# Token statistics reach all partitions through memory instead of through products with ones

**Profile.** One profiled execution on the slowest core, in us unless ns is written; L12 is line 12 of the kernel. 1 busy time (PEld: TensorE's weight loads), 2 busy tenths in 40 slices (PEclk: granted clock), 3 DMA queues, 4 the chain that ended last, 5 costly groups with the idle time before them and its releaser, 6 DMA issues.

```text
span 1718.4 us, 31695 instructions; the slowest of 8 cores (1713.0 to 1718.4 us)
## 1 busy us (share of the span) xinstructions
PE 1685.4 (98%) x7996; PEld 783.1 (46%) x7996; DVE 1291.1 (75%) x1815; ACT 919.2 (53%) x1429; POOL 1033.4 (60%) x847
## 2 busy tenths in 40 slices
PE   7999999999999999999999999999999999999998
PEld 3444444444444444444444444444445444444443
DVE  4979998878667997777776777767766877777676
ACT  2466686665554564445444778887445333333333
POOL 0446676776455796555455777777655655555555
PEclk9999999999999999999999999999999999999999
DMA  9247754455436332123227434343215543432213
GB/s 280 83 150 213 214 183 149 158 185 174 144 113 192 119 127 69 50 86 106 88 69 205 125 108 131 108 140 90 69 50 164 173 138 126 142 103 76 85 64 99
DMA packets 112109, 221.13 MB, mean 129 GB/s; under 512 B 14144, under 2 KB 21312, under 8 KB 111936
## 3 DMA queue, kind: packets, MB, share of 16 engines
q1 hardware_dynamic: 111936, 219.11, 40.8%
HBM read 155.10 MB, written 63.96 MB: 127 GB/s over the span
## 4 chain that ended last, share of the span: by engine, by line
PE 88%; DVE 5%; issue 2%; DMA 2%; ACT 1%; POOL 1%; SPq 1%; DVEq 0%; ACTq 0%; POOLq 0%
PE PB L691 12%; PE PB L682 12%; PE PB L683 12%; PE PB L693 12%; PE PB L800 10%; PE PB L781 10%; PE PB L763 9%; PE PB L750 9%; DMA XT<-xT 1%; DMA WS<-wqk 1%; DVE ACQ L1177 1%; DVE COL L1227 1%; DVE XN L1203 1%; DVE YP L1244 1%; PE PB L620 0%
## 5 line engine op out<-in xcount | busy, mean ns | idle before, releaser
L1470 POOL TENSOR_TENSOR ACC<-ACC,TMP 128x512 f32<-128x512 f32 x510 | 655.6, 1287 | 512.9 <-ACT TMP L926 490.1
L1244 DVE SCALAR_TENSOR_TENSOR YP<-PB,CST,YP 128x512 f32<-128x512 f32 x896 | 670.2, 748 | 202.5 <-PE PB L683 157.8
L926 ACT ACTIVATE TMP<-PB,CST 128x512 f32<-128x512 f32 x494 | 338.4, 685 | 624.5 <-PE PB L693 620.6
L1261 DVE SCALAR_TENSOR_TENSOR ACC<-PB,CST,ACC 128x512 f32<-128x512 f32 x514 | 383.7, 747 | 169.2 <-PE PB L693 151.5
L691 PE MATMUL PB<-Y,Q 128*128 128x512 bf16 x1024 | 388.0, 379 | 6.2 <-DVE YP L1244 6.1
L682 PE MATMUL PB<-H,Q 128*128 128x512 bf16 x1024 | 388.1, 379 | 0.1
L683 PE MATMUL PB<-H,Q 128*128 128x512 bf16 x1024 | 388.1, 379 | 0.0
L693 PE MATMUL PB<-Y,Q 128*128 128x512 bf16 x1024 | 388.1, 379 | 0.0
L800 PE MATMUL PB<-PP,VT 128*128 128x512 bf16 (+2 forms) x960 | 263.5, 347 | 0.0
L763 PE MATMUL PB<-XC,BT 128*128 128x512 bf16 (+3 forms) x960 | 260.7, 347 | 1.6 <-DVE BT L1268 1.6
L781 PE MATMUL PB<-WV,XC 128*128 128x512 bf16 x768 | 247.2, 379 | 0.0
(11 more groups left out here) (107 smaller groups left out, 1271.5 us busy)
## 6 DMA issues: line engine op xcount, KB each, us to landing
Q<-hq SPq DMA_DIRECT2D x192, 256.0 KB, 2.9
QST<-q SPq DMA_DIRECT2D x64, 512.0 KB, 5.4
hq<-Q SPq DMA_DIRECT2D x64, 256.0 KB, 2.7
XNAT<-x SPq DMA_DIRECT2D x16, 512.0 KB, 8.4
hS<-SOUT SPq DMA_DIRECT2D x28, 256.0 KB, 2.3
SIN<-hS SPq DMA_DIRECT2D x28, 256.0 KB, 3.0
hP<-PST SPq DMA_DIRECT2D x28, 256.0 KB, 3.1
PP<-hP SPq DMA_DIRECT2D x28, 256.0 KB, 4.2
```

What stands on the lines that cost most here:

```text
L926: scalar.activation(TMP[u % 4][:], PB[ffn_bank(n)][:], AF.Identity, scale=sc).then_inc(a_f2, 1)
L1244: vector.scalar_tensor_tensor(YP[K % 2][:], PB[ffn_bank(n)][:], S1[:, k * 8 + g:k * 8 + g + 1], YP[K % 2][:], ALU.mult, ALU.add).then_inc( ...
L1261: vector.scalar_tensor_tensor(ACC[:, g, :], PB[ffn_bank(n)][:], sc, ACC[:, g, :], ALU.mult, ALU.add).then_inc(v_f2, 1)
L1470: gpsimd.tensor_tensor(ACC[:, g, :], ACC[:, g, :], TMP[u % 4][:], ALU.add).then_inc(g_acc, 1)
```

**Old kernel.**

| what | value |
|---|---|
| time, median of 2 runs | 1747.6 us (1740.04 to 1755.16) |
| profiled execution, its own time | 1719.99 us |
| its span, slowest core | 1718.4 us |
| TensorE busy | 1685.4 us, 98% |
| VectorE, ScalarE, GpSimd busy | 1291.1, 919.2, 1033.4 us |
| DMA, share of 16 engines; rate | 40.8%; 129 GB/s |
| chain that ended last | TensorE 88%, VectorE 5%, DMA 2% |
| granted TensorE clock, the 8 cores | 0.996 to 0.998 |

**Computes.**

```python
xn = _layernorm(x)                        # x: 8 x 2048 x 1024, f32
# attention on xn; softmax over the whole causal score matrix of a sequence
q = xn @ Wq + bq; k = xn @ Wk + bk; v = xn @ Wv + bv
scores = where(causal, q @ k.T / 32, -1e30)
e = exp(scores - max(scores)); attn = (e / sum(e)) @ v
# feed-forward with a second layer norm and dequantized weights, on xn
h = (xn - mean(xn)) * rsqrt(var(xn) + 1e-5) * gamma + beta
y = silu(h @ w1 + b1)                     # 1024 -> 4096
ffn = xn + 0.5 * (y @ w2 + b2)            # 4096 -> 1024
out = x + attn + ffn
```

**Modification.** Groups R of chunks 2 to 0, with their diagonal products and copies, are taken out. In their place SyncE stores the three columns of MR of a chunk to memory (each element 4 bytes, in token order), and loads the 3 x 512 values on all 128 partitions into ROWS (768 KB written in SBUF). Chunk 3 keeps its products. Attention begins at slot 9 instead of slot 0, and its pace behind slot 700 gets a second goal, the end of output chunk 0 at slot 1540. Slots of the normalizing of chunks 2 to 0 become constants near the former ones. The loads of the probabilities use a ring of 8 semaphores instead of 16.

```diff
     if _J == 3:
-        GROUPS += [("R", 2, _r) for _r in range(3)]
     for _i in range(ND):
         GROUPS.append(("B", _J, _i))
...
-        if (_J, _c) == (1, 1):
-            GROUPS += [("R", 0, _r) for _r in range(3)]
-    if _J == 3:
-        GROUPS += [("R", 1, _r) for _r in range(3)]
...
-ASTART = 0
+ASTART = 9
 AMID = 700
+AO1 = 1540
 AEND = 2040
...
-            goal += (total - goal) * min(1.0, (n + 1 - AMID) / (AEND - AMID))
+            goal += (first - goal) * min(1.0, (n + 1 - AMID) / (AO1 - AMID))
+            goal += (total - first) * min(1.0, max(0, n + 1 - AO1) / (AEND - AO1))
...
-    PROD[_p] = (0, gend("R", 2, 2) + 3 + 19 * _r, gend("R", 1, 2) + 4 + 25 * _r, gend("R", 0, 2) + 4 + 14 * _r)[_q]
+    PROD[_p] = (0, 12 + 19 * _r, 173 + 25 * _r, 530 + 15 * _r)[_q]
...
+    last = max(t for t, name, i in dve if name == "st")
+    for c in (1, 0):
+        sp.append((last + 1, "rwst", c))
+        sp.append((PROD[15] + 13 if c == 1 else 517, "rwld", c))
...
-            w.wait_ge(a_row, n_row(c, 2))
+            if c == 3:
+                w.wait_ge(a_row, 3)
+            else:
+                w.wait_ge(d_rld, 16 * (3 - c))
...
         n_lo(15)
-        dg(2)
...
+        def rwst(c):
+
+            w.wait_ge(v_st, 30 if c == 2 else 45)
+            for r in range(3):
+                sync.dma_start(out=hR_h[c, r].rearrange("(t p) -> p t", p=128), in_=MR[:, r, 4 * c:4 * c + 4],
+                               allow_slow_non_contiguous=True).then_inc(d_rst, 16)
+
+        def rwld(c):
+            w.wait_ge(d_rst, 48 if c == 2 else 144)
+            if c == 2:
+                w.wait_ge(p_n, 16)
...
+            sync.dma_start(out=ROWS[c][:], in_=hR_h[c].partition_broadcast(128)).then_inc(d_rld, 16)
...
         xnst(7)
+        rwst(2)
+        rwld(2)
```

More of the change, by code:

```diff
@@ L93, in group_cost @@
         return [0.5] * ND
-    if kind == "R":
-        return [4.0]
     if kind in ("X", "Z"):
@@ L115, in plan_attention @@
     total = sum(w for _, w in costs)
+    first = sum(w for q, w in costs if q <= GIDX["O", 0, 7])
     per_slot = [0] * NSLOT
@@ L233, in timetable @@
         t = GEND[q] + 2
[L234 to L237, removed]
+        if kind == "B":
             extra.append((t + 2, "blo", (a, b)))
@@ L283, in timetable @@
             act.append((t, "rbev", 0))
-        elif kind == "R":
-            act.append((t, "rowev", (a, b)))
         elif kind == "B":
@@ L310, in timetable @@
             else:
+                if a == 1:
+                    ld = max(ld, SLOT2[3 * NF - 1, b] + 8)
                 sp.append((ld, "hfld", u))
@@ L385, in build_nc @@
     hP_h = dram("hP", [NSG, 128, 2, CW], BF16, "Internal")
+    hR_h = dram("hR", [3, 3, CW], F32, "Internal")
     _rsv = nc.alloc_sbuf_tensor("arena_reserve", [128, 212800], mybir.dt.uint8)
@@ L518, in build_nc @@
     d_acc, d_out, d_sst = ring("d_acc", ND), ring("d_out", 5), ring("d_sst", 3)
-    d_sld, d_pst, d_p = ring("d_sld", 4), ring("d_pst", 4), ring("d_p", 16)
+    d_sld, d_pst, d_p = ring("d_sld", 4), ring("d_pst", 4), ring("d_p", 8)
+    d_rst, d_rld = sem("d_rst"), sem("d_rld")
     d_wv, d_hf, d_hx = ring("d_wv", 4), ring("d_hf", 5), ring("d_hx", 2)
@@ L705, in att_free @@
                 w.wait_ge(a_rc, 2)
-            elif kind == "R":
-                w.wait_ge(a_row, n_row(a, b))
             elif kind == "B":
@@ L726, in attention @@
                 att_free(q)
[L727 to L730, removed]
+                if kind == "K":
                     w.wait_ge(v_ac, 2 * ND)
@@ L794, in attention @@
                         m = PIDX[a, j]
-                        w.wait_ge(d_p[m % 16], 16 * (m // 16 + 1))
+                        w.wait_ge(d_p[m % 8], 16 * (m // 8 + 1))
                         w.wait_ge(a_v, 2 * j + b // 4 + 1)
@@ L849, in rowev @@
         def rowev(c, r):
[L850 to L857, removed]
+            w.wait_ge(p_row, r + 1)
+            scalar.activation(ROWS[c][:, r, :], PB[7][:], AF.Copy).then_inc(a_row, 1)
         def cb_ev():
@@ L1047, in prog_act @@
                 hh(i)
-            elif name == "rowev":
-                rowev(*i)
             elif name == "sqrt":
@@ L1145, in dg @@
             w.wait_ge(d_cst, 16)
[L1146 to L1151, removed]
+            w.wait_ge(v_st, 15)
             for r in range(3):
@@ L1406, in prog_dve @@
                 stats(*i)
-            elif name == "dg":
-                dg(i)
             elif name == "blo":
@@ L1588, in xtld @@
             sync.dma_start(out=XT[c][p % ND][:], in_=xT_h[dt, :, c * CW:c * CW + CW]).then_inc(d_xt[p % 2], 16)
+        def rwst(c):
[7 more added lines that the diff above has]
+                w.wait_ge(p_n, 16)
+            elif c == 1:
+                w.wait_ge(g_hs, 16)
+                w.wait_ge(v_xn, 16)
+            else:
+                w.wait_ge(a_cq[0], NF)
+                w.wait_ge(a_cq[1], NF)
+            sync.dma_start(out=ROWS[c][:], in_=hR_h[c].partition_broadcast(128)).then_inc(d_rld, 16)
         def xnst(p):
@@ L1702, in pld @@
                 w.wait_ge(d_pst[i], 16 * 10)
-            w.wait_ge(d_p[m % 16], 16 * (m // 16))
+            w.wait_ge(d_p[m % 8], 16 * (m // 8))
             if m >= 8:
@@ L1710, in pld @@
                 w.wait_ge(p_a, GIDX["O", 1, 7] + 1)
-            sync.dma_start(out=PP[m % 32][:, :, 0:wd], in_=hP_h[m, :, :, 0:wd]).then_inc(d_p[m % 16], 16)
+            sync.dma_start(out=PP[m % 32][:, :, 0:wd], in_=hP_h[m, :, :, 0:wd]).then_inc(d_p[m % 8], 16)
         def hfld(u):
@@ L1769, in prog_sp @@
                 xnst(i)
+            elif name == "rwst":
+                rwst(i)
+            elif name == "rwld":
+                rwld(i)
             elif name == "rst":
```

**Effect.** The kernel now needs 2.6% more time.

The kernel became slower. The median over all its executions is 1773.14 us (1769.47 to 2103.03, 12 runs) against 1722.26 us of the kernel before on the same chip (10 runs); the ratio is 1.0262 with a 95% interval of 1.0215 to 1.0309.

What follows compares the result with a forecast made beforehand. TensorE, busy 98% of the span, was taken as the bound; 7.7 us freed less 2 us for the load gave about 6 us. From 1747.6 us that is 1741; weighing earlier runs it said 1739 us, range 1714 to 1752.

Steps and rivals of the forecast that it cites:

- Nine products with ones are worth 7.7 us of TensorE: Chunks 2 to 0: nine of twelve row products removed, each holding TensorE 0.85 us, free 7.7 us.
- VectorE's lost diagonal products just about pay for the later start of attention, and the waits on YP change by 1 or 2 us: Start of the slots: VectorE starts 1.9 us earlier, offsetting attention from slot 9; YP waits, 6.1 us, change 1 or 2.
- The load of chunk 2 can go out at 119 us and land at 128, at the price of 2 us: After the prologue: 768 KB broadcast takes about 9.3 us, first use at 129.2 us; 2 us taken back as tight.
- Chunks 1 and 0 have some ten slots of room: Later broadcast loads, chunks 1 and 0: some ten slots of room before use, so no cost was put on them.
- The strongest way to the other side: Start of the slots: 4-byte stores over 15 us stall SyncE, VectorE, TensorE; clock falls, 1765 us; slower by over 2% 0.04.

**Why the prediction was wrong.**

The main cause of the loss: the rows were stored in 4-byte elements, 512 to a store, written from 128 partitions to neighbouring places, and such stores hold up the transfers behind them: the three of chunk 2 landed after 15.3 to 18.6 us, and 256 KB behind the six others landed 38 to 43 us after the first of these went out. With the same 2 KB stored as one contiguous run the kernel took 1720.37 us where the changed kernel takes 1773.14 us; with 16-byte runs 1729.23 us. With as many 4-byte elements added to the contiguous stores, four cores took 1718 to 1734 us where the elements lie 64 bytes apart, and 1763 to 1770 us where they lie next to each other.

Point by point:

- *Nine products with ones are worth 7.7 us of TensorE.* Right as a size: their records fell from 24 to 6, and 12.4 to 3.1 us busy. It wasn't a gain of the kernel, though. With cheap stores and all else as changed, the ratio to the kernel before was 1.0005 (0.9955 to 1.0055). TensorE's listed waits there came to 30.4 us against 26.0, and the granted clock was 0.76 between 130 and 140 us where it had been 1.00; that these two use up the 7.7 us is argued, not measured apart. The load of chunk 2 waits for the end of the prologue in SyncE's order, so the weights behind it went out at 117.9 us instead of 109.0; ScalarE waited 7.0 us for the transfers there, VectorE for XT 6.8 us, and TensorE for these two 1.7 and 4.3 us.
- *VectorE's lost diagonal products just about pay for the later start of attention, and the waits on YP change by 1 or 2 us.* About right: with contiguous stores these waits came to 7.8 us against 6.1, though 4.3 of them were one new wait behind the transfers.
- *The load of chunk 2 can go out at 119 us and land at 128, at the price of 2 us.* This step failed. It priced the load, which was even faster than estimated (6.7 us, not 9.3), and put no price on the stores, for which no row stood. The load went out at 134.03 us, when the last of the three stores had landed, 18.6 us after its issue. TensorE waited 18.7 us for weights by way of ScalarE and 4.1 us for x by way of VectorE, both late behind the load, and ran on at a granted clock of 0.50 to 0.66. With only chunk 2 back on products, the 18.7 us were gone and the time was 1755.19 us.
- *Chunks 1 and 0 have some ten slots of room.* This failed too, and cost more. The room was that of the rows' own user. The transfers behind the six stores have their own users: the store of hX that ScalarE waits for landed 18.3 us after an issue that had itself been held up, and TensorE stood for 31.8 us. On four other cores the issue was not held up, hX took 33.9 to 37.5 us, and TensorE stood for 26.5 to 30.7 us.
- *The strongest way to the other side: 4-byte stores over 15 us, SyncE, VectorE and TensorE stand, the clock falls, 1765 us.* This kind of loss is what happened, with a chance of 0.04 for slower. The step had only one of its two places, the start of the slots, and the longer wait there came through ScalarE, which it didn't name. That 1765 lies within 1% of 1773.14 is in part luck: its base was 1747.6 us, the median of two runs, where ten runs of the kernel before gave 1722.26, so that the loss was put at some 20 us and measured 51. An unpriced operation with 4608 elements ahead of every later transfer deserved a far larger chance.

On what the small writes do, the first theory tried here, about 13 ns for each piece wherever it stands, fell twice: one store alone delayed XT behind it to 23.8 us (with the six stores spread over the slots the execution took 1807.21 us), and the same pieces 64 bytes apart land in a median of 4.6 us, against 24.3 us. The trace shows where the time of the first three isn't: the packets of the first three stores are recorded before 118 us, and nothing of that queue until the load at 134. The Trainium skill, "DMA: Bandwidth & Descriptors", section "Anatomy of one DMA — SWDGE (gpsimd) path", says that a completion semaphore can't fire until the last byte is confirmed in the target memory, and puts most of a transfer's fixed 2 us there. The trace fits that kind of wait, for a transfer issued by SyncE, and shows 15 us and more in place of 2.

The Trainium skill, "DMA: Bandwidth & Descriptors", section "Specifications", says that below 512 bytes a transfer is read, modified and written. That fits a loss by writes that fall into the same stretch, but small size alone isn't enough: the elements 64 bytes apart are just as small, and with them the long waits were gone. No run shows the mechanism itself.

Two things stay open. Elements 64 bytes apart also spread a store over 32 KB instead of 2 KB, and no run separates sharing a stretch of 64 bytes from crowding a small region. Why one store alone cost about as much as three wasn't settled either; all eight cores store at about the same time, and a kernel in which only one core stores wasn't tried.

**What to carry to other kernels.**

A transfer is priced by its pieces and where they land as well as by its bytes: 2 KB in neighbouring 4-byte elements took 24.3 us in the median, 768 KB in long runs 6.7 us. Store from one partition's row in one contiguous run (what it costs to bring the values there was not measured), or keep at least 16 bytes together, which left 1729.23 us. And when a transfer goes into a queue that everything shares, ask who stands behind it: here the rows' own user had room, and the users of the weights and of hX had none.

**What was not expected of the hardware.**

- The packets of three stores were all recorded within 4 us of the first issue, while their landing took 15.3 to 18.6 us.
- Behind six such stores another transfer crawled: 32.9 us for a store of 256 KB that took 2.3 us in the median of the kernel before.
- With 4-byte elements next to each other, SyncE needed 16.9 to 23.5 us to issue six stores on four cores and 3.2 to 3.3 us on the other four, and hX behind them landed hardly sooner there, 38 to 42 us after the first of the six against 42 to 43 us on the others; with 16-byte runs it needed 2.80 us.
- Taking the same stores apart in time made it worse: 1807.21 us for the spread stores against 1771.85 us in a row.
